# Value products of two key tiles issued back to back in an adaLN attention + MoE kernel

## What was changed

The steps of key tiles 0 and 1 of a group take the time in the order that tile 1 had, and those of tiles 2 and 3 the time of tile 3; within a pair the lower tile stands first.

```diff
@@ attention_steps
             for g in range(2):
-                for k in range(TT):
+                for k in (1, 3):
                     first, last = WHEN["value_sum"][g]
                     at = (g + (LAST_SLOT[k] + 1) / SLOTS) / 2 + first + (last - first) * k / (TT - 1)
-                    spread(s, (at, at), [("value_sum", 2 * s + g, k)])
+                    spread(s, (at, at), [("value_sum", 2 * s + g, k - 1), ("value_sum", 2 * s + g, k)])
```

## The computation

```python
h = _layernorm(x) * (1 + ca) + sa
# attention, per batch and head
att = einsum('bhtd,bhsd->bhts', q, k) / sqrt(hd) + causal_mask
w = softmax(att)
z = einsum('bhts,bhsd->bhtd', w, v)          # the value products
x = x + ga * (z.transpose(0, 2, 1, 3).reshape(B, T, D) @ Wo.T)
h = _layernorm(x) * (1 + cb) + sb
probs = softmax(h @ gate_w)                  # top 2 of 8 experts
x = x + gb * sum_over_top2(p_e * (silu(h @ w1[e]) * (h @ w3[e])) @ w2[e])
```

## Baseline

| what | value |
|---|---|
| median of 3 runs | 570.66 us (568.32 to 572.77) |
| the profiled execution, its time | 568.03 us |
| the profiled execution, its span | 566.3 us |
| mean granted TensorE clock | 0.923 of full speed |
| PE busy | 497.4 us, 88% of the span |
| VectorE busy | 327.7 us, 58% |
| ScalarE busy | 179.4 us, 32% |
| value products (line 975) | 512 instructions, 48.7 us busy, first 84.6 us, last 293.7 us |

### One profiled run, no edit

How to read it: one execution, slowest core, us unless ns; L and a number is a source line. 1 busy time by engine, 2 the same in 40 slices (tenths; PEclk the granted TensorE clock), 3 DMA queues, 4 the chain that set the end, 5 groups by cost and what they waited for, 6 DMA issues and landing times.

```text
span 566.3 us, 10081 instructions
## 1 busy us (share of the span) xinstructions
PE 497.4 (88%) x3514; PEld 359.1 (63%) x3514; DVE 327.7 (58%) x738; ACT 179.4 (32%) x374; POOL 220.5 (39%) x235
## 2 busy tenths in 40 slices
PE   3959697999998989989986599799999999999990
PEld 1432353456554655546534488799999999999980
DVE  4358664875889776788256356855444453544420
ACT  1330153765566645755751311010110101011100
POOL 3320010221342265145418604764544445156542
PEclk9985597999999998999996689899999999999995
DMA  8299644724556091929267403754444344635321
GB/s 290 100 160 213 153 109 60 143 34 100 70 116 96 32 188 59 140 75 363 97 230 248 130 21 60 174 93 78 69 74 72 70 75 69 198 62 85 55 39 19
DMA packets 48177, 64.00 MB, mean 113 GB/s; under 512 B 5364, under 2 KB 38332, under 8 KB 48096
## 3 DMA queue, kind: packets, MB, share of 16 engines
q1 hardware_dynamic: 39104, 48.88, 36.4%
q0 software_dynamic: 9024, 14.47, 15.1%
HBM read 44.05 MB, written 21.39 MB: 116 GB/s over the span
## 4 chain that ended last, share of the span: by engine, by line
PE 48%; DMA 21%; issue 10%; DVE 10%; POOL 4%; SPq 3%; ACT 2%; DVEq 0%; POOLq 0%; ACTq 0%
PE mx L854 17%; DMA out<-xs,arena 9%; PE st L864 6%; DMA arena<-split_dram 6%; PE pv L975 5%; PE mx L931 4%; PE st L958 3%; SPq L531 3%; PE misc L910 3%; DMA split_dram<-arena 3%; PE mx L935 2%; PE misc L997 2%; DMA out<-sum_dram 2%; DVE row_max L1254 1%; PE st L962 1%
## 5 line engine op out<-in xcount | busy, mean ns | idle before, releaser
L854 PE MATMUL mx<-arena 128*128 128x128 f32 x1248 | 157.0, 281 | 8.8 <-DVE arena L1158 8.8
L854 PEld LDWEIGHTS mx<-arena 128*128 128x128 f32 x1248 | 152.6, 197 | 12.1 <-DVE arena L1158 10.4
L1254 DVE TENSOR_REDUCE row_max<-mx 128x1 f32<-128x512 f32 (+3 forms) x176 | 108.3, 637 | 42.4 <-PE mx L935 40.6
L776 ACT ACTIVATE arena<-st 128x512 f32<-128x512 f32 (+1 forms) x176 | 92.7, 555 | 55.6 <-PE st L962 53.2
L1164 DVE TENSOR_TENSOR arena<-arena,mx 128x512 f32<-128x512 f32 x39 | 26.8, 687 | 106.9 <-PE mx L854 106.9
L931 PE MATMUL mx<-arena 96*128 96x128 bf16 (+3 forms) x256 | 70.1, 332 | 21.1 <-DMA arena<-split_dram 15.9
L725 ACT ACTIVATE arena<-mx 128x512 f32<-128x512 f32 x39 | 23.3, 597 | 200.7 <-PE mx L854 200.7
L864 PE MATMUL st<-arena 128*128 x312 | 73.9, 380 | 0.9 <-DVE xs L1180 0.9
L650 POOL DMA_INDIRECT sum_dram<-xs,arena x26 | 41.4, 1593 | 75.4 <-DVE xs L1180 74.8
L958 PE MATMUL st<-arena 99*128 99x512 bf16 (+3 forms) x256 | 63.0, 307 | 0.0
L931 PEld LDWEIGHTS mx<-arena 96*128 96x128 bf16 x256 | 22.6, 104 | 63.7 <-DVE row_max L1254 27.5
(11 more groups left out here) (178 smaller groups left out, 537.1 us busy)
## 6 DMA issues: line engine op xcount, KB each, us to landing
arena<-split_dram SPq DMA_DIRECT2D x96, 128.0 KB, 6.0
arena<-w SPq DMA_DIRECT2D x24, 512.0 KB, 8.7
split_dram<-arena SPq DMA_DIRECT2D x16, 384.0 KB, 2.3
arena<-routed_dram SPq DMA_DIRECT2D x39, 129.5 KB, 2.1
xs<-x SPq DMA_DIRECT2D x4, 512.0 KB, 8.8
sum_dram<-xs SPq DMA_DIRECT2D x4, 512.0 KB, 10.1
arena<-wmod SPq DMA_DIRECT2D x3, 512.0 KB, 6.4
mods<-mod_dram SPq DMA_DIRECT2D x1, 1536.0 KB, 8.6
```

The lines of the kernel that those rows point to most:

```text
L776: act.activation(probs[k][:, h0:h0 + nh, :], src, ACT.Exp).then_inc(exp_done, 1)
L854: ins = pe.matmul(bank[:, i * P:(i + 1) * P], up_w[k % 2][:, which, j, i * P:(i + 1) * P], xg_cols[:, j, :], start=(i == 0 and j == 0), st ...
L1254: dve.tensor_reduce(row_max[:, u % 2, i, h0:h0 + nh], mx[f % 2][:, 0:nh * w].rearrange("p (h s) -> p h s", h=nh), AX_X, ALU.max).then_inc( ...
```

## On the chip

The edit cost 0.63% of the run time.

The changed kernel took 571.55 us (median of 20 runs, 567.87 to 578.05), the kernel before 569.57 us beside it (20 runs, 563.48 to 573.64). The ratio is 1.0063, 95% interval 1.0038 to 1.0088: slower by 3.6 us, where 566.5 us had been forecast.

A forecast was written before the change was run, and what follows sets the result against it. TensorE was taken to set the pace through attention: 28 joins at 0.24 us save 6.7 us of PE time, and with about a third lost some 4.2 us arrive, giving 566.5 us, range 562.0 to 571.0.

The forecast's parts named there:

- the unit boundaries and waits: Attention stage: the first unit, unit boundaries (stack-load waits, 6.7 us in three) and router chain, not bound by PE.
- two thirds: Share of the 6.7 us PE saving expected to reach the end, about a third being lost: some 4.2 us.
- put off by about 3 us: Key tile 0's value product runs about 3 us later, holding ScalarE longer; no stall of PE expected in even groups.
- The size of a join: Two adjacent value-product bursts save 0.58 + 0.36 + 0.09 - 0.79 = 0.24 us of PE; 28 new joins, 6.7 us.
- The way to the other side: Reserve of score tiles too short: PE waits some 0.8 us in each of 14 groups; 575 us; slower: chance 0.11.

## Review

### Why the prediction was wrong

The forecast was 566.5 us, 571.0 at most, and the change came out at 571.55, slower by 0.63% (0.38 to 0.88%).

**The main cause: the change moves eight products of key tile 0 from in front of TensorE's waits to behind them, and there they cover nothing.** They are those of the first and the last group in each four. Moved there without being joined (but in the very last group), they alone made the kernel 1.59% slower (1.02 to 2.17%), 9.0 us of the 567.7 of the kernel before in that series, or 1.1 us for each of the eight (0.7 to 1.5 by the interval). The product's own length, 1.00 us and an entry gap of 0.09, lies in that range. A wait that had held one product's worth of work now holds none and grows by as much, as one wait for VectorE did, from 1.85 to 2.94 us; over the eight groups these waits grew from 9.4 to 18.2 us in the changed kernel, of which at least 2.0 us is a load that landed later. Joining the same eight pairs measured 1.53% (0.68 to 2.38%), so being adjacent is not what hurts. Where the product stayed ahead of those waits, with 20 other pairs joined, the harm was gone (0.9979 of before, 0.9939 to 1.0020). Two other parts were not taken apart from this: ScalarE's holds, and a lower clock behind some of the waits.

**The step that failed: the unit boundaries and waits were put down only as places where "about a third" of the saving is lost, and taking the product away from in front of them was put at nothing.** The prediction sized a saving on PE, found PE the busiest engine at 48.15 of 50 us, and let two thirds arrive. It looked at what the later product would hold up (ScalarE) and not at what the earlier product had been filling: the eight moved products cost 9.0 us in place of nothing. The busy share of 96% came about in part because the waits had such work in front of them. A reading behind this step was wrong as well: tile 0's product was said to be put off by about 3 us. In the kernel before, tile 0's product starts 2.9 to 4.3 us ahead of tile 1's in the second and third group of each four, but 5.0 to 10.5 us ahead in seven of the eight others, and that is where the waits lie.

**The size of a join was right.** A join is one burst of 32-column products less to enter and leave. Its 0.24 us was worked out for the 128 and 256 column pair and, with no row to go by, taken over for the larger one; that guess held: the large pair measured 1.64 us against 1.00 + 0.78 + 0.09, a saving of 0.23.

**How much of a saving arrives stays open.** The prediction let two thirds arrive. With 20 pairs joined and nothing moved past a long wait, 4.6 us of TensorE were saved and 0.21% was measured, 1.2 us, with an interval from 3.5 us faster to 1.1 us slower, which holds two thirds as well as nothing. With only the 12 pairs of key tiles 2 and 3 joined (2.8 us) the ratio was 1.0006 (0.9966 to 1.0045), yet the medians of all runs, 567.55 and 565.92 us against 569.83, are 2.3 and 3.9 us faster. In both traces the waits for stack loads are longer than before, 10.0 and 9.0 us against 6.7. An estimate from these parts: eight products exposed at 1.09 less 0.23 us cost 6.9 us, the other 20 joins give back 1.2 to 4.6, so 2.3 to 5.7 us slower; 3.6 was measured.

**The way to the other side was named with the wrong mechanism.** It had TensorE waiting on a ScalarE held by the put-off product. ScalarE was held, 28.8 us in eight waits, but with a second buffer that took the holds away the kernel still took 570.71 us (ratio 1.0032, 0.9991 to 1.0073), and TensorE's waits for stack loads and for VectorE stayed at 9.8 and 8.5 us, where the change has 10.6 and 8.1. With the change TensorE waited only 0.6 us for ScalarE's exponentials, against the 11 us that this way had put there. The holds are long because ScalarE stands behind a product that itself stands behind TensorE's wait. A cost of their own is not excluded: the two ratios differ by 0.3%, half of the slowdown, with overlapping intervals.

**What stays open.** The wait for stack loads depends also on when a load lands: the load that TensorE awaited until 149.53 us before and 151.50 after was issued at 137.20 and 137.17, so that 2.0 us of that wait's growth is not PE's earlier arrival. Over the traces of all eight kernels the same load took 12.3 to 14.6 us from first issue to first use, in no order that follows the change. The growth of this one wait is therefore no measure of the cost; the timed runs are.

### What to carry to other kernels

Before work that is always ready is moved later, look at the waits between its old place and its new one: if its engine waits there, or would without the work, the work was cover, and moving it can cost up to its full length (1.09 us at one wait here) even where it is cheaper in the new place. Leave bursts apart that a wait separates; joining only the others did no harm here, and a gain from it was not shown. A busy share near 100% does not say that the order of the work is free.

### What the runs showed of the hardware

Behind a wait the granted clock did not always fall. With the eight pairs joined, a wait of 3.33 us was followed by a pair of 3.21 us, and one of 3.22 us by a pair of 1.71 us, in the same execution, with a granted clock of 0.50 over the first pair and 1.00 over the second (start, duration, work; the lines between are left out):

```profile
153.48 0.40 PE L933 MATMUL mx<-arena 96*128 96x128 bf16 x4 [3.33 <-DMA arena<-split_dram]
...
154.33 3.21 PE L977 MATMUL pv<-arena 128*32 128x512 f32 x16
```

```profile
223.87 0.40 PE L933 MATMUL mx<-arena 96*128 96x128 bf16 x4 [3.22 <-DMA arena<-split_dram]
...
224.69 1.71 PE L977 MATMUL pv<-arena 128*32 128x512 f32 x16
```

Those are the two levels, 1.2 and 2.4 GHz, and the longer time is near the double that half the clock would give. In the kernel before, a wait of 2.31 us was followed by a granted clock of 0.50 (213.20 to 216.20 us). The Trainium skill, "TensorE: Matmul & The Clock Gate", section What's actually happening, says that the throttled state is the default and that activity releases it; the traces agree that it is met behind idle time, and show that idle time of one length may or may not bring it. So the pair behind a wait took up to 1.5 us longer (3.21 less 1.71); only part of that is due to the move, since tile 1's product stood behind the wait before the change too (1.51 us at 214.69, against 0.85 elsewhere).
